# Reordering the gate stage of a graph layer: weight split, transposes of u, the normalising of x and the last tile's chain

## The edit

The last unit's weights (unit 21) are split as soon as they have landed, on ScalarE and VectorE alike, and their second four are loaded ahead of the loads of z and x. `gate(0, 0)` is issued ahead of the transposes of tiles 2 and 3. u of tile t + 2 is transposed and split during tile t, and was u of tile t + 1; its load stands at another place in SyncE's order. The normalised x is written by GpSimd, which also does the addition of the bias ahead of it. For the last tile, `scale_n` of tile 8 is ahead of the square root, `scale_n` of tile 9 is shared by ScalarE and VectorE, and two of the maxima come later.

```diff
@@ -413,20 +413,23 @@
             load_xd(0)
             for i, v in enumerate((gamma, beta)):
                 sp.dma_start(ln_t[:, i, :], v.rearrange("(k p) -> p k", p=P), allow_slow_non_contiguous=True).then_inc(s_bc, 16)
+            for k in range(STG, KT):
+                sp.wait_ge(last_lo, k - STG + 1)
+                load_w(21 * KT + k, k)
             sp.wait_ge(ur_out, 32)
             sp.wait_ge(tr_ready, 2 * NT + 8)
             load_z(0)
             sp.wait_ge(th_done, 2)
             load_xd(1)
             load_z(1)
-            for k in range(STG, KT):
-                sp.wait_ge(last_lo, k - STG + 1)
-                load_w(21 * KT + k, k)
+            sp.wait_ge(r_ready, 1)
+            load_u(2)
             for t in range(2, NT):
-                sp.wait_ge(r_ready, t - 1)
-                load_u(t)
                 sp.wait_ge(xb_ready, t - 1)
                 load_xd(t)
+                if t + 1 < NT:
+                    sp.wait_ge(r_ready, t)
+                    load_u(t + 1)
                 sp.wait_ge(y2_ready, 2 * (t - 1))
                 load_z(t)
 
@@ -576,11 +579,13 @@
             def transpose_a(t):
                 pe.wait_ge(a_in[t % 2], 16 * (t // 2))
                 transpose_tile(A[t % 2], 2 * NT + 2 * t, t)
+            pe.wait_ge(y_free, stored(20) + 1)
+            gate(0, 0)
             pe.wait_ge(y_free, stored(20) + 2)
             pe.wait_ge(ul2_in, 32)
             for t in (2, 3):
                 transpose_u(t)
-            for t, j in ((0, 0), (1, 0), (0, 1), (1, 1)):
+            for t, j in ((1, 0), (0, 1), (1, 1)):
                 gate(t, j)
             def transpose_n(t):
 
@@ -596,9 +601,9 @@
 
             for t in range(2, NT):
                 gate(t, 0)
+                if t + 2 < NT:
+                    transpose_a(t + 2)
                 transpose_n(t - 2)
-                if 2 < t < NT - 1:
-                    transpose_a(t + 1)
                 gate(t, 1)
             for t in (NT - 2, NT - 1):
                 transpose_n(t)
@@ -737,7 +742,7 @@
                 n = nr(t)
                 if t == 0:
                     act.wait_ge(s_bc, 32)
-                for k in range(KT):
+                for k in range(KT if t < NT - 1 else KT // 2):
                     if k % 4 == 0:
                         act.wait_ge(nt_ready, 2 * t + k // 4 + 1)
                     ins = act.activation(XnT[t][:, k, :], nb[k // 4][:, (k % 4) * TP:(k % 4) * TP + n], ACT.Identity,
@@ -745,39 +750,29 @@
                 ins.then_inc(xn_ready, 1)
 
             act.wait_ge(y_ready, 20 * NT)
+            for k in range(STG):
+                w_split_hi(16 * (20 * 2 + k // STG + 1), 1, k)
             for t in (2, 3):
                 for h in range(2):
                     tr_half(2 * NT + 2 * t + h, t, h)
-            def norm_x(t):
-
-                s, n = t % 2, nr(t)
-                act.wait_ge(th_done, t + 1)
-                act.wait_ge(x_in[s], 16 * (t // 2 + 1))
-                if t == 0:
-                    act.wait_ge(s_nm, 1)
-                act.activation(A[s][0:n, :], Xx[s][0:n, :], ACT.Identity, bias=nmean[0:n, t:t + 1],
-                               scale=mv[0:n, t, 1:2]).then_inc(xl2_ready, 1)
-
+            for k in range(STG, KT):
+                w_split_hi(16 * (20 * 2 + k // STG + 1), 1, k)
             tanh_u(0)
             tanh_u(1)
-            norm_x(0)
-            norm_x(1)
-            for k in range(KT):
-                w_split_hi(16 * (20 * 2 + k // STG + 1), 1, k)
             for t in range(NT):
                 if t >= 2:
+                    if t + 2 < NT:
+                        for h in range(2):
+                            tr_half(2 * NT + 2 * (t + 2) + h, t + 2, h)
                     scale_n(t - 2)
+                if t == NT - 1:
+                    scale_n(NT - 2)
                 act.wait_ge(sd_ready, len(LN_GROUPS) + t + 1)
                 act.activation(ln_small[t % 2][0:TP, 0:1], ln_small[t % 2][0:TP, 0:1], ACT.Sqrt).then_inc(sd_done, 1)
                 norm_z(t)
                 if t + 2 < NT:
                     tanh_u(t + 2)
-                    if t >= 2:
-                        for h in range(2):
-                            tr_half(2 * NT + 2 * (t + 2) + h, t + 2, h)
-                    norm_x(t + 2)
-            for t in (NT - 2, NT - 1):
-                scale_n(t)
+            scale_n(NT - 1)
 
             for t in range(NT):
                 n = nr(t)
@@ -1086,11 +1081,19 @@
             done(dve.memset(neg_magic, -MAGIC))
             dve.tensor_scalar(nmean[0:TP, :], nmean[0:TP, :], -1.0, None, ALU.mult).then_inc(s_nm, 1)
             dve.wait_ge(s_nm, 1)
-            for t in range(4):
-                lo_half(dve, 2 * NT + 2 * t, t)
-            for k in range(KT):
+            def last_split(k):
                 dve.wait_ge(w_hi_done, 21 * KT + k + 1)
                 dve.tensor_tensor(w_lo[:, 1, k, :], w_stage[:, k % STG, :], f(w_hi[:, 1, k, :]), ALU.subtract).then_inc(last_lo, 1)
+
+            for t in range(2):
+                lo_half(dve, 2 * NT + 2 * t, t)
+            for k in range(STG):
+                last_split(k)
+            for t in (2, 3):
+                lo_half(dve, 2 * NT + 2 * t, t)
+            for k in range(STG, KT):
+                last_split(k)
+
             def largest(t):
 
                 dve.wait_ge(xn_ready, t + 1)
@@ -1121,21 +1124,27 @@
                     dve.scalar_tensor_tensor(y2j, zj, nmean[0:n, t:t + 1], rj, ALU.add, ALU.add).then_inc(y2_ready, 1)
                     dve.wait_ge(y2_ready, 2 * t + j + 1)
                     done(dve.bn_stats(stats[0:n, j, :], y2j))
+                    if j == 0 and 2 <= t < NT - 2:
+                        lo_half(dve, 2 * NT + 2 * (t + 2), t + 2)
                 if t >= 2:
                     dve.wait_ge(n_ready, t - 1)
                 done(dve.bn_aggr(mvt, stats[0:n, 0:2, :].rearrange("p a b -> p (a b)")))
                 dve.tensor_scalar(small[0:n, 0:1], mvt[:, 1:2], 1.0 + LN_EPS, LN_EPS * LN_EPS, ALU.mult, ALU.add).then_inc(sd_ready, 1)
-                if t >= 2:
+                if 2 <= t < NT - 1:
                     largest(t - 2)
                 dve.wait_ge(sd_done, len(LN_GROUPS) + t + 1)
                 done(dve.reciprocal(small[0:n, 0:1], small[0:n, 0:1]))
                 dve.tensor_scalar(small[0:n, 4:5], mvt[:, 0:1], small[0:n, 0:1], -1.0, ALU.mult, ALU.mult).then_inc(rs_ready, 1)
                 if t + 1 < NT:
                     add_x(t + 1)
-                if 2 <= t < NT - 2:
-                    lo_half(dve, 2 * NT + 2 * (t + 2), t + 2)
-            for t in (NT - 2, NT - 1):
-                largest(t)
+            largest(NT - 3)
+            largest(NT - 2)
+            dve.wait_ge(nt_ready, 2 * NT)
+            for k in range(KT // 2, KT):
+                ins = dve.tensor_scalar(XnT[NT - 1][:, k, :], nb[1][:, (k % 4) * TP:(k % 4) * TP + nr(NT - 1)], ln_t[:, 0, k:k + 1],
+                                        ln_t[:, 1, k:k + 1], ALU.mult, ALU.add)
+            done(ins)
+            largest(NT - 1)
 
             dve.wait_ge(xn_maxed, NT)
             dve.tensor_reduce(gmx[0:P, :], amax[0:P, :], AX.X, ALU.max).then_inc(gm_in, 1)
@@ -1292,13 +1301,18 @@
             pool.dma_start(EV[0:TP, :], bgate.unsqueeze(0).to_broadcast([TP, D])).then_inc(s_bg, 16)
             for t in range(NT):
                 s, n = t % 2, nr(t)
-                a, r, z, b = (q[0:n, :] for q in (A[s], Rr[s], Zz[s], EV))
-                pool.wait_ge(xl2_ready, t + 1)
-                pool.tensor_tensor(r, r, a, ALU.subtract).then_inc(r_ready, 1)
+                a, xx, r, z, b = (q[0:n, :] for q in (A[s], Xx[s], Rr[s], Zz[s], EV))
                 if t == 0:
                     pool.wait_ge(s_bg, 16)
                 pool.wait_ge(z_in[s], 16 * (t // 2 + 1))
                 pool.tensor_tensor(z, z, b, ALU.add).then_inc(base_step, 1)
+                pool.wait_ge(x_in[s], 16 * (t // 2 + 1))
+                pool.wait_ge(th_done, t + 1)
+                if t >= 4:
+                    pool.wait_ge(tr_ready, 2 * NT + 2 * (t + 1))
+                pool.tensor_scalar(a, xx, mv[0:n, t, 1:2], nmean[0:n, t:t + 1], ALU.mult, ALU.add).then_inc(xl2_ready, 1)
+                pool.wait_ge(xl2_ready, t + 1)
+                pool.tensor_tensor(r, r, a, ALU.subtract).then_inc(r_ready, 1)
                 pool.wait_ge(r_ready, t + 1)
                 pool.wait_ge(base_step, t + 1)
                 pool.tensor_tensor(z, z, r, ALU.mult).then_inc(base_ready, 1)
```

## The program it belongs to

```python
def _rgcn(x, edge_index, edge_type, weight, root, bias):
    src, dst = edge_index
    out = x @ root + bias
    for r in range(8):
        mask = (edge_type == r).astype(x.dtype)
        sums = segment_sum(x[src] * mask[:, None], dst, num_segments=n)
        cnt = segment_sum(mask, dst, num_segments=n)
        out = out + (sums / jnp.maximum(cnt, 1.0)[:, None]) @ weight[r]
    return out

def gnn(x):
    u = _rgcn(x, ...)
    z = jnp.concatenate([u, x], axis=1) @ w_gate + b_gate
    return jnp.tanh(u) * z + x * (1.0 - z)

def ffn(x, weight, gamma, beta):
    xn = _layernorm(x) * gamma + beta
    xq = _fake_quant_act(xn)            # one scale for all, max(|xn|) / 127
    wq = _ternary_quant_weight(weight)
    return xq @ wq.T

x = x + gnn(_layernorm(x))              # x is 1250 x 1024, float32, 20000 edges
x = x + ffn(x)
```

## Where the time went without the edit

| | |
|---|---|
| measured time, median of 3 runs | 1573.08 us (1571.92 to 1575.92) |
| profiled execution, its own time | 1573.03 us |
| its span, first to last instruction | 1571.3 us |
| mean granted TensorE clock | 0.983 |
| TensorE busy | 1507.9 us (96%) |
| VectorE busy | 995.7 us (63%) |
| GpSimd busy | 744.3 us (47%) |
| ScalarE busy | 572.8 us (36%) |

### Profiler output for the unedited kernel

One profiled execution on the slowest core, in us unless ns is written; L12 is line 12 of the kernel. 1 busy time (PEld: TensorE's weight loads), 2 busy tenths in 40 slices (PEclk: granted clock), 3 DMA queues, 4 the chain that ended last, 5 costly groups with the idle time before them and its releaser, 6 DMA issues.

```text
span 1571.3 us, 21841 instructions
## 1 busy us (share of the span) xinstructions
PE 1507.9 (96%) x6780; PEld 1182.3 (75%) x6780; DVE 995.7 (63%) x1772; ACT 572.8 (36%) x921; POOL 744.3 (47%) x667
## 2 busy tenths in 40 slices
PE   6999999999999999999999999999979999979968
PEld 5877877777777878788787887878767878757744
DVE  6466904984984355555355655538868888368776
ACT  3311122111111334333233433426434555355762
POOL 3222213221322677777467777536546665055520
PEclk9999999999999999999999999999989999979989
DMA  6343532221212555555555555567785878643213
GB/s 222 107 155 108 167 113 99 75 73 66 80 65 95 159 162 178 163 174 163 148 153 165 164 170 160 155 213 236 218 204 162 247 221 218 199 143 115 94 64 131
DMA packets 106103, 235.79 MB, mean 150 GB/s; under 512 B 20525, under 2 KB 22180, under 8 KB 105994
## 3 DMA queue, kind: packets, MB, share of 16 engines
q0 software_dynamic: 38368, 107.06, 24.8%
q1 hardware_dynamic: 67626, 127.41, 23.6%
HBM read 173.32 MB, written 63.64 MB: 151 GB/s over the span
## 4 chain that ended last, share of the span: by engine, by line
PE 81%; DVE 8%; DMA 4%; issue 3%; ACT 2%; POOL 1%; SPq 0%; DVEq 0%; POOLq 0%; ACTq 0%
PE yb L502 22%; PE yb L504 22%; PE yb L503 22%; PE ab L483 3%; PE ab L484 3%; PE perm_b L493 2%; DVE y_home L1121 1%; PE yb L614 1%; PE cnt_b L483 1%; PE perm_b L484 1%; PE cnt_b L484 1%; PE perm_b L483 1%; PE ab L614 1%; DMA gath<-y_dram,idx_all 1%; DMA agg<-in_ffn_weight 1%
## 5 line engine op out<-in xcount | busy, mean ns | idle before, releaser
L502 PE MATMUL yb<-w_hi,xt_hi 128*128 128x512 f32 (+1 forms) x1680 | 671.9, 400 | 17.7 <-DVE w_lo L1093 9.8
L504 PE MATMUL yb<-w_hi,xt_lo 128*128 128x512 f32 (+1 forms) x1680 | 664.9, 396 | 0.0
L503 PE MATMUL yb<-w_lo,xt_hi 128*128 128x512 f32 (+1 forms) x1680 | 664.5, 396 | 0.0
L502 PEld LDWEIGHTS yb<-w_hi,xt_hi 128*128 128x128 f32 (+1 forms) x1680 | 314.4, 187 | 97.5 <-DVE xt_lo L333 9.8
L504 PEld LDWEIGHTS yb<-w_hi,xt_lo 128*128 128x128 f32 (+1 forms) x1680 | 314.1, 187 | 78.1
L503 PEld LDWEIGHTS yb<-w_lo,xt_hi 128*128 128x128 f32 (+1 forms) x1680 | 314.6, 187 | 75.1
L644 ACT ACTIVATE evict<-yb 128x512 f32<-128x512 f32 (+1 forms) x190 | 113.2, 596 | 689.7 <-PE yb L504 689.7
L1224 POOL DMA_INDIRECT gath<-y_dram,idx_all x264 | 262.5, 994 | 144.2 <-DVE msg_lo L998 63.7
L1188 POOL TENSOR_TENSOR w_lo<-w_stage,w_hi 128x512 fp32r<-128x512 f32 x64 | 105.2, 1644 | 322.9 <-ACT w_hi L628 308.7
L1221 POOL DMA_INDIRECT w_slot<-inv_dram,idx_all x176 | 178.5, 1014 | 92.0 <-issue 41.1
L998 DVE SCALAR_TENSOR_TENSOR msg_lo<-gath,w_slot,msg_hi 128x512 fp32r<-128x512 f32 x132 | 99.1, 751 | 142.7 <-ACT msg_hi L696 141.9
(11 more groups left out here) (244 smaller groups left out, 1594.7 us busy)
## 6 DMA issues: line engine op xcount, KB each, us to landing
w_stage<-in_weights SPq DMA_DIRECT2D x174, 256.0 KB, 3.4
y_dram<-evict SPq DMA_DIRECT2D x144, 256.0 KB
agg<-in_ffn_weight POOLq DMA_DIRECT2D x16, 512.0 KB, 4.1
rz_dram<-evict SPq DMA_DIRECT2D x27, 256.0 KB
agg<-in_x SPq DMA_DIRECT2D x9, 512.0 KB, 4.3
agg<-rz_dram SPq DMA_DIRECT2D x9, 512.0 KB, 3.8
gath<-y_dram,idx_all POOLq DMA_INDIRECT x264, 3.8
gath<-in_x SPq DMA_DIRECT2D x8, 512.0 KB, 4.7
```

The lines of the kernel that those rows point to most:

```text
L502: pe.matmul(o, xh, w_hi[:, s, k, :], start=k == 0, stop=False)
L503: pe.matmul(o, xh, w_lo[:, s, k, :], start=False, stop=False)
L504: return pe.matmul(o, xl, w_hi[:, s, k, :], start=False, stop=k == KT - 1)
```

## On the chip

New time over old: 0.9927, so faster.

The changed kernel took 1562.42 us (median of 4 runs, 1561.66 to 1563.99) against 1572.5 us before (median of 4): ratio 0.9927, 95% interval 0.9904 to 0.9951, that is 10.1 us less (7.7 to 15.1 by the interval). Its profiled execution took 1563.04 us with a span of 1561.3 us.

What follows compares the result with a forecast made beforehand. The prediction held that no single engine bounds the gate stage, where the change acts. Head 5, steady 5.5 and tail 3.5 us sum to 14 us less, so 1559 us, 8 times in 10 between 1550 and 1568.

Steps and rivals of the forecast that it cites:

- The steady term: Steady tiles: u two tiles ahead removes VectorE's 2.98 us wait; 0.9 us less on each of 6 tiles, 5.5 us.
- the forecast ring: Steady tile: round from y2 over load of z, GpSimd, load of u, transposes and gate(t,1), put at 13.3 us.
- The head term: Stage's head: early split and gate(0,0) first remove TensorE's 9.8 us idle; GpSimd then holds tiles, so 5 us less.
- The tail term: Last tiles: tile 8's scaling leaves the path, halving the last scaling gives 1 us more; 3.5 us less.
- The way to slower: Steady tiles: three two-input VectorE operations lose 2 us each beside GpSimd; tile 15.7 us, kernel 1581 us; chance of slower 0.04.

## Review

### Why the prediction came out as it did

The measured 10.1 us (1562.4 us) lie inside the forecast range of 1550 to 1568 us, and 4 us short of the forecast 14 us. Its three terms missed in both directions: the steady part gave more than forecast, head and tail less. That the sum came out as near as it did is in part luck.

**The main cause.** Before, a tile of the steady part took 14.16 us, set by a round over VectorE and ScalarE, in which VectorE waited 2.98 us for ScalarE's copy of the next transposed u and 1.9 us more inside its join of z and the gate product. After it, TensorE's own products and transposes set the pace: they take 12.86 us and follow one another without a wait, and VectorE now waits 0.9 to 2.75 us a tile for them. From the statistics of tile 2 to those of tile 8 that is 77.2 us instead of 84.9, 7.7 us of the 12.4 us that the profile shows between the last eviction (ScalarE's copy of the last product ahead of the stage out of PSUM) and the end. With u transposed two tiles ahead as the only change, the same six tiles took 77.6 us; with the normalising of x on GpSimd (and the bias first) as the only change 79.7 us. The two shorten the same tile in different ways, and with both in place TensorE's work is the floor: their gains there of 7.3 and 5.2 us don't add up, and taking the normalising back to ScalarE in the full change left it at 1561.3 us (0.9911 against 0.9927, intervals that overlap).

**The steady term (5.5 us forecast, 7.7 measured).** The prediction had the wait of 2.98 us go and a tile of 13.3 us follow, set by TensorE or by a ring from the join over the load of z, GpSimd, the load of u, the transposes and the gate product. The wait went, and both limits show. TensorE's products with `gate(t, 1)` start 12.87 us apart, below the 13.1 to 13.4 us that the prediction gave TensorE. The statistics of tiles 2 to 7 come 13.18 to 13.22 us apart, close to the forecast ring, though over a shorter way: VectorE's second join ends, the load of z is issued within 0.03 us, GpSimd works through that tile, and the second join of the next tile ends 0.54 to 0.56 us behind GpSimd's last product. This ring is read from the trace of the changed kernel; no run moved it alone. It didn't lengthen the stage, as VectorE's wait for TensorE took up the difference, shrinking from 2.75 us to 1.46. These five tiles gave 0.98 us each, 4.9 us, as forecast. What the term missed is the sixth, 11.22 us instead of 14.01: TensorE has no transposes of u left for tile 8 (its products start 12.06 us apart), and the second join took 1.77 us instead of the 2.61 of the tile ahead. In part that is no gain but a shift, as the transposes of u for tile 4 moved ahead of the statistics of tile 2, into the head.

**The head term (5 us forecast, 2.4 measured).** This step failed in size and missed a mechanism. TensorE's wait of 9.8 us for the last weights did go, and GpSimd did hold the next tiles, as forecast: VectorE waited 8.6 us for its product of tile 0. But the transposes of u for tile 4 now stand ahead of gate(2, 1), and TensorE waited 11.9 us for the load of that u, which is issued once GpSimd has subtracted for tile 2, with a granted clock of 0.73 over the 16 us that hold this wait. The prediction named a late u only as part of its way to a slower kernel, at 4 us. Nor was that wait alone the cause: with these transposes behind gate(2, 1) tile 2 came 3.6 us earlier, tile 3 took 3.6 us longer, and the kernel took 1561.8 us. What held tile 3 was the order of SyncE's loads, z of tile 3 behind u of tile 4; with that order changed as well, tile 3 came 3.6 us earlier and the kernel took 1557.7 us (ratio 0.9905 against 0.9912; these intervals overlap, and it is the traces that show the gain). Splitting the weights early and gate(0, 0) first, as the only change, took 0.4 us off (ratio 0.9986 to 1.0010): VectorE's wait turned into one of 11.3 us for GpSimd.

**The tail term (3.5 us forecast, 1.3 measured from tile 8's statistics).** The chain behind the last gate product did shorten by 4.6 us, from 12.9 to 8.3 us. But the last gate product is used 8.7 us after tile 8's statistics instead of 5.35 us, 3.35 us later, because TensorE had become the limit. The prediction added terms of two limits as if the second didn't move when the first did. With the chain's rearrangement as the only change the kernel took 1569.6 us, 3.1 us less, close to the forecast 3.5.

**The way to slower.** The forecast rival was that VectorE's operations with two inputs would lose up to 2 us more each to a busier GpSimd, for a tile of 15.7 us; how it came to 15.7 the prediction doesn't show. GpSimd's time a tile rose from 7.85 to 8.6 us, and the second join, which follows gate(t, 1), did grow from 1.3 us to as much as 2.6 us; the first fell from 2.7 to about 2.05 us (2.53 in tile 8). That growth is why the statistics came 13.2 us apart and not 12.87. Since VectorE still had a wait for TensorE in every tile, it didn't lengthen the stage. The page "SBUF — State Buffer" of the Trainium skill says in its part on the two sides of SBUF that of a VectorE operation with two SBUF inputs and a GpSimd operation that reads SBUF, the one that starts first takes their shared pair of ports for its whole instruction, and the other blocks. The traces agree: the join ended 0.54 and 0.56 us after GpSimd's subtraction, in two kernels in which it had started 0.26 and 0.98 us behind it, and VectorE's product with one input from PSUM took 0.68 or 0.69 us in all tiles.

**A theory of mine that fell after the result.** I had held that moving the normalising to GpSimd gives nothing by itself, as VectorE's 2.98 us wait stays. The wait stayed and the kernel took 1564.1 us, 8.6 us less. The traces show three places where ScalarE and GpSimd come free of each other: the weights' split no longer stands behind a normalising that waited 4.88 us for x of tile 1; GpSimd no longer stands 16.36 us until ScalarE has normalised x of tile 2, and ends its products for that tile 47.5 us behind the eviction instead of 52.9; and in later tiles it starts its subtraction earlier against VectorE's join, which then waits less. The first three tiles gained 6.5 us. The early split by itself gives little of that: with the weights split early as the only change, 1.0 us was left at tile 2. How the rest divides between the normalising and the bias added ahead was not tried.

**Left open.** Of the 12.4 us that the profile shows from the last eviction on, the medians show 10.1. The eviction itself started 2.4 us later in the profiled execution after than in the one before, with the same code ahead of it. Over all ten profiles it scatters by 3.5 us, so this is read as scatter; no run shows that it is nothing else.

### What to carry to other kernels

When several parts of a change act on the same repeating tile, find the next engine's own time for it (here TensorE, 12.86 us against 14.16) and count the gain once, up to that floor; look for work that leaves the first or the last tile, which a steady tile doesn't show; then move every later term to the new limit, as what comes behind may start later than before. A transpose or load issued earlier on one engine is a place where that engine stands still: look up what its data wait for, and what stands behind it in the queue that issues the load. An operation moved to another engine is worth more than its duration if what it waited for had held other work behind it.

### What the runs showed of the hardware

In the changed kernel GpSimd took 1.19 to 1.27 us for its tensor_scalar of 128x1024 float32 in seven of the ten tiles (1.63 to 2.18 us in the others), half of the 2.40 us of its tensor_tensor of the same size; the prediction had no row for it. ScalarE's activation with scale and bias for the same job took 1.24 us.

TensorE's granted clock was lower around its idle time in both kernels: 0.67 in the 22 us that held the 9.8 us of idle time before; after the change 0.73 in the 16 us that held the 11.9 us, 0.84 in the 16 us behind them, and 1.00 in the steady tiles, where TensorE doesn't wait. The eight transposes right behind that wait took 1.97 us (at 1409.83 us), and the same eight of the next tile 1.03 us (at 1425.22 us).
